# A token tower with a mixture of experts: packed task tables, zero rows and late weights on other queues, eight more products before the first keys

**Profile.** One profiled execution on the slowest core, in us unless ns is written; L12 is line 12 of the kernel. 1 busy time (PEld: TensorE's weight loads), 2 busy tenths in 40 slices (PEclk: granted clock), 3 DMA queues, 4 the chain that ended last, 5 costly groups with the idle time before them and its releaser, 6 DMA issues.

```text
span 370.3 us, 10161 instructions
## 1 busy us (share of the span) xinstructions
PE 277.0 (75%) x2498; PEld 229.3 (62%) x2498; DVE 260.2 (70%) x1011; ACT 169.5 (46%) x492; POOL 179.0 (48%) x323
## 2 busy tenths in 40 slices
PE   4978888999888823224669998699959997899500
PEld 1745656676665612113527998699949996799500
DVE  5766244589899697878605888488847885788546
ACT  2454633667767445101114665366535664466200
POOL 7023510202575777777501655247835864588400
PEclk9695969999999675555569999999998999999955
DMA  3899999900011111159996543134423343231096
GB/s 57 167 349 354 349 352 273 231 5 0 25 61 38 53 51 52 51 147 212 206 201 185 139 118 89 39 87 111 106 50 79 98 107 79 67 102 47 28 350 218
DMA packets 64364, 49.38 MB, mean 133 GB/s; under 512 B 7417, under 2 KB 60216, under 8 KB 64312
## 3 DMA queue, kind: packets, MB, share of 16 engines
q1 hardware_dynamic: 53386, 36.45, 37.5%
q0 software_dynamic: 4096, 8.53, 7.3%
q10 hardware_dynamic: 6830, 3.79, 4.7%
HBM read 30.46 MB, written 18.29 MB: 132 GB/s over the span
## 4 chain that ended last, share of the span: by engine, by line
PE 62%; DVE 20%; issue 6%; ACT 4%; DMA 3%; DVEq 2%; ACTq 1%; POOL 1%; SPq 0%; POOLq 0%
PE scores L856 8%; PE routed L866 8%; PE context L866 7%; PE turned L856 4%; PE projected L856 4%; PE scores L849 4%; PE scores L670 4%; PE scores L687 3%; DVE h L1613 3%; PE context L704 2%; PE scores L877 2%; PE scores L690 2%; PE projected L641 2%; DMA experts<-expert_outputs 1%; DVEq L1602 1%
## 5 line engine op out<-in xcount | busy, mean ns | idle before, releaser
L1140 ACT ACTIVATE stage_area<-scores,stage_area 128x128 f32<-128x128 f32 x128 | 47.0, 367 | 62.7 <-PE scores L856 58.3
L517 POOL DMA_INDIRECT dispatched_rows<-experts,pick_row x64 | 63.7, 995 | 24.8 <-issue 17.6
L549 POOL DMA_INDIRECT expert_outputs<-stage_area,block_rows_i x64 | 64.2, 1002 | 18.6 <-POOL block_rows_i L547 17.5
L856 PE MATMUL scores<-stage_area 128*128 128x128 f32 x256 | 52.8, 288 | 5.7 <-DVE stage_area L1565 5.6
L1134 ACT COPY stage_area<-experts 128x258 f32 x128 | 50.8, 398 | 8.6 <-DVE stage_area L1569 6.5
L856 PEld LDWEIGHTS scores<-stage_area 128*128 128x128 f32 x256 | 40.6, 198 | 7.7 <-DVE stage_area L1565 7.2
L1565 DVE COPY stage_area<-scores 128x128 f32<-128x128 f32 x128 | 35.9, 280 | 13.4 <-PE scores L849 13.4
L866 PE MATMUL routed<-experts,stage_area 128*128 x256 | 39.9, 279 | 3.9 <-ACT stage_area L1140 3.9
L544 POOL TENSOR_TENSOR rows_done<-block_rows,no_row 128x1 f32<-128x1 f32 x64 | 12.5, 196 | 56.2 <-DVE stage_area L1582 54.2
L866 PE MATMUL context<-experts,stage_area 128*128 x256 | 39.6, 277 | 0.0
L849 PE MATMUL scores<-ident,stage_area 128*128 128x128 f32 x128 | 35.2, 275 | 4.1 <-issue 4.1
(11 more groups left out here) (266 smaller groups left out, 591.5 us busy)
## 6 DMA issues: line engine op xcount, KB each, us to landing
experts<-in_L_ffn_W_dram SPq DMA_DIRECT2D x12, 1024.0 KB, 11.9
stage_area<-dispatched_rows SPq DMA_DIRECT2D x128, 66.0 KB
dispatched_rows<-pad_rows SPq DMA_DIRECT2D x4, 1056.0 KB
experts<-expert_outputs SPq DMA_DIRECT2D x4, 1024.0 KB, 8.9
dispatched_rows<-pad_rows SPq DMA_DIRECT2D x41, 66.0 KB
experts<-in_L_ffn_W_dram SPq DMA_DIRECT2D x2, 896.0 KB, 11.3
dispatched_rows<-pad_rows ACTq DMA_DIRECT2D x24, 66.0 KB
experts<-in_L_ffn_W_dram SPq DMA_DIRECT2D x10, 128.0 KB, 2.5
```

The lines of the kernel that those rows point to most:

```text
L517: nc.gpsimd.indirect_dma_start(x_rows, bass.IndirectOffsetOnAxis(ap=pick_row[:, c % 2, q, j:j + 1], axis=0), payload[:, c % 2, q, j, :], N ...
L549: nc.gpsimd.indirect_dma_start(y_rows, bass.IndirectOffsetOnAxis(ap=block_rows_i[:, b:b + 1], axis=0), y_blocks[:, b, :], None).then_inc(s ...
L856: nc.tensor.matmul(h_bank[k][t % 2][:, 0:128], w1[:, k, :], xT_t[:, t % 2, :], start=True, stop=True).then_inc(s(f"h_ps{k}"), 1)
L1140: nc.scalar.activation(hT_t[:, t % 2, 0, :], h_bank[0][t % 2][:, 0:128], ACT.Relu, bias=w_now[:, t % W_BUFS, FF:FF + 1]).then_inc(s("hT0"), 1)
```

**Timings so far.**

| | before |
|---|---|
| time, median of 3 runs | 370.43 us (369.68 to 370.84) |
| the profiled execution: time, span | 372.32 us, 370.3 us |
| PE busy | 277.0 us (75%) |
| DVE busy | 260.2 us (70%) |
| ACT busy | 169.5 us (46%) |
| POOL busy | 179.0 us (48%) |
| chain that ended last | PE 62%, DVE 20%, issue 6%, ACT 4%, DMA 3% |
| mean granted PE clock | 0.852 of full speed |

**Task.**

```
h = tok_ref(ids)                                   # 16 x 128 x 128, layer norm at the end
h = h + attn_ref(layernorm(h))                     # softmax(QK^T/4) V, out projection, layer norm
x = layernorm(h)
c1 = top 2 of 8 groups, softmax of the two         # x @ g1
c2 = top 2 of 8 experts in each group, softmax     # x @ g2[g]
y[e] = relu(x @ W1[e] + b1[e]) @ W2[e] + b2[e]     # 64 experts, 128 -> 256 -> 128
h = h + sum over the 4 picked experts of c1 * c2 * y[e]
```

**Patch.**

- Tables: four experts' numbers are packed into one word (6 bits each, 32 words), three blocks' numbers into one word (7 bits each, 43 words). Each engine loads its words once, ahead of task 0, and takes a task's number out with a shift and a mask. DVE packs the words with eight small operations more.
- Pads: SP writes 32, ACT 32. ACT issues 24 of its own ahead of the first bias copy and eight behind the last.
- Biases: `combT` and the two banks of `scores` are doubled, and PE turns the next chunk before it multiplies the present one.
- Late weights: all 18 halves by SP, twelve among the first sixteen row loads and six behind them, none by ACT; PE and ACT wait for them at task 48 and not at 16.
- PE: 14 products of constants ahead of task 0 in place of 26, and eight new ones between the first queries and keys and the first scores.

```diff
@@ -71,13 +71,16 @@
     NB = N * PICKS // P
     NT = NE + NB
     RING = 16
-    TURN = 32
-    WARM, SPINS = 5, 26
+    EXPERT_WORDS, EXPERT_BITS = 32, 6
+    BLOCK_WORDS, BLOCK_BITS = 43, 7
+    EXPERTS_FULL = 48
+    FIRST_ROWS = 4
+    WARM, SPINS = 5, 14
     W_BUFS = 4
     PR = 8
-    BY_SP = 5
+    BY_SP = 4
+    PADS_EARLY = 3
     LATE = 9
-    SOONER = 4
     assert T == P and D == P and FC == 2
     x_rows = nc.dram_tensor("dispatched_rows", [NE * REGION + P, ROWLEN], F32, kind="Internal").ap()
@@ -192,8 +195,8 @@
         wide = [take([P, CH, NE]) for i in range(2)]
         pick_max = take([P, HB, P])
-        again(BLOCKS + TILES)
-        combT = take([NE, 512])
+        again(BLOCKS + TILES - 2 * P)
+        combT = take([NE, 2, 512])
         again()
         weighed = take([P, 3, NE])
@@ -215,11 +218,13 @@
         x_t = take([P, RING, ROWLEN])
         xT_t = take([P, 2, P])
         hT_t = take([P, 2, FC, P])
-        tab_e = take([1, P], I32)
+        tab_e = take([1, EXPERT_WORDS], I32)
         tab_r = take([1, P], I32)
-        tab_b = take([1, P], I32)
+        tab_b = take([1, BLOCK_WORDS], I32)
         pad_at = take([1, NE], I32)
         block_last = take([1, NB], I32)
+        word_e = take([1, EXPERT_WORDS])
+        word_b = take([1, BLOCK_WORDS])
         y_in = experts[:].rearrange("p e w -> p (e w)")[:, 0:N * PICKS].rearrange("p (c n) -> p c n", c=NCH)
@@ -343,7 +348,16 @@
                               ).then_inc(s("experts_late"), 16)
         TABLES = 5
-        LATES = 4 + 2 * (LATE - SOONER)
+        LATES = 2 * LATE
+
+        def field(eng, words, t, bits, top):
+            k, last = t // len(words), (NT - 1) // len(words)
+            v = eng.snap(words[t % len(words)], min_val=0, max_val=top << (bits * last))
+            if k:
+                v = v >> (bits * k)
+            if k < last:
+                v = v & ((1 << bits) - 1)
+            return nc.s_assert_within(v, 0, top, skip_runtime_bounds_check_because="the word was packed from numbers not over top")
         block = ctx.enter_context(nc.Block())
@@ -403,10 +417,13 @@
                 sp.wait_ge(s(f"dispatched{k}"), 16 * PICKS * sum(ROUTED[k::2]))
             sp.wait_ge(s("combine"), RC)
             for r in range(RING):
+                if r == RING - 2:
+                    sp.wait_ge(s("bias_ps"), NCH)
                 rows_in(0, r)
-                k = r - (RING - 2 * (LATE - SOONER))
-                if k >= 0:
-                    late_half(sp, NE - LATE + SOONER + k // 2, k % 2)
+                if r >= FIRST_ROWS:
+                    late_half(sp, NE - LATE + (r - FIRST_ROWS) // 2, (r - FIRST_ROWS) % 2)
+            for k in range(RING - FIRST_ROWS, 2 * LATE):
+                late_half(sp, NE - LATE + k // 2, k % 2)
             sp.wait_ge(s("padded_rest"), 16 * (NE - 2 * PR))
             with sp.Fori(1, NT // RING) as it:
                 sp.load(row_regs, tab_r[0:1, bass.ds(it * RING, RING)])
@@ -811,6 +828,7 @@
             pe.wait_ge(s("emb_done"), CH)
             pair_turned(0).then_inc(s("xT_ps"), 1)
             queries_keys(0)
+            spin(8)
             for n in range(LATEST):
                 batch(n)
@@ -825,24 +843,27 @@
             nc.tensor.matmul(RB[0:1, 384:384 + NB], ones[:, 0:1], block_le[:], start=True, stop=True
                              ).then_inc(s("tab_ps"), 1)
+            def combine_turned(c):
+                pe.wait_ge(s("combine"), c + 1)
+                ge(pe, "combT", c - 1)
+                for q in range(CH):
+                    ins = nc.tensor.transpose(scores[0:NE, 2 * (c % 2), 128 * q:128 * q + 128],
+                                              combine[:, c * CH + q, :], ident[:])
+                ins.then_inc(s("combT_ps"), 1)
+
             def biases(c):
-
-                pe.wait_ge(s("combine"), c + 1)
-
-                ge(pe, "combT", c)
+                pe.wait_ge(s("combT"), c + 1)
+                ge(pe, "bias_added", c - 1)
                 for q in range(CH):
-                    ins = nc.tensor.transpose(scores[:, 0, :][0:NE, 128 * q:128 * q + 128], combine[:, c * CH + q, :], ident[:])
-                ins.then_inc(s("combT_ps"), 1)
-                pe.wait_ge(s("combT"), c + 1)
-                ge(pe, "bias_added", c)
-                for q in range(CH):
-                    ins = nc.tensor.matmul(scores[:, 1, :][:, 128 * q:128 * q + 128], combT[:, 128 * q:128 * q + 128], b2_sb[:],
-                                           start=True, stop=True)
+                    ins = nc.tensor.matmul(scores[:, 1 + 2 * (c % 2), 128 * q:128 * q + 128],
+                                           combT[:, c % 2, 128 * q:128 * q + 128], b2_sb[:], start=True, stop=True)
                 ins.then_inc(s("bias_ps"), 1)
+            combine_turned(0)
             for c in range(NCH):
+                if c + 1 < NCH:
+                    combine_turned(c + 1)
                 biases(c)
-
             def task_in(t):
                 pe.wait_ge(s(f"tile_loaded{t % RING}"), 16 * (t // RING + 1))
@@ -867,11 +887,11 @@
                                            start=(k == 0), stop=(k == FC - 1))
                 ins.then_inc(s("y_ps"), 1)
-            regs = [pe.alloc_register(f"expert_p{r}") for r in range(TURN)]
+            regs = [pe.alloc_register(f"expert_p{r}") for r in range(EXPERT_WORDS)]
             pe.wait_ge(s("table_ready"), TABLES)
             pe.wait_ge(s("experts_in"), 16 * 2 * -(-(NE - LATE) // E))
             pe.wait_ge(s("bias_added"), NCH)
-            pe.load(regs, tab_e[0:1, 0:TURN])
+            pe.load(regs, tab_e[0:1, :])
             pe.wait_ge(s("nearly_sent"), 1)
             for i in range(SPINS):
                 nc.tensor.matmul(scores[:, 2, :], ones[:], ones[:].unsqueeze(1).broadcast_to([P, 4, P]), start=True,
@@ -883,9 +903,7 @@
             task_in(2)
             task_up(1)
             for t in range(1, NT):
-                if t % TURN == 0:
-                    pe.load(regs, tab_e[0:1, t:t + TURN])
-                if t == RING:
+                if t == EXPERTS_FULL:
                     pe.wait_ge(s("experts_late"), 16 * LATES)
                 if t + 2 < NT:
                     task_in(t + 2)
@@ -1101,34 +1119,37 @@
             def combT_copy(c):
                 act.wait_ge(s("combT_ps"), c + 1)
-                ge(act, "bias_ps", c)
-                nc.scalar.copy(combT[:], scores[0:NE, 0, :]).then_inc(s("combT"), 1)
+                ge(act, "bias_ps", c - 1)
+                nc.scalar.copy(combT[:, c % 2, :], scores[0:NE, 2 * (c % 2), :]).then_inc(s("combT"), 1)
             act.wait_ge(s("table_ready"), 1)
-            regs = [act.alloc_register(f"expert{r}") for r in range(TURN)]
+            regs = [act.alloc_register(f"expert{r}") for r in range(EXPERT_WORDS)]
+
+            def pads(k):
+                lo = (BY_SP + k) * PR
+                act.load(regs[0:PR], pad_at[0:1, lo:lo + PR])
+                for r in range(PR):
+                    row = act.snap(regs[r], min_val=0, max_val=NE * REGION - P)
+                    act.dma_start(x_rows[bass.ds(row, P), :], pad_rows[:]).then_inc(s("padded_rest"), 16)
+
+            for k in range(PADS_EARLY):
+                pads(k)
             for c in range(NCH):
                 combT_copy(c)
-                if c < NCH - 1:
-                    lo = BY_SP * PR + c * PR
-                    act.load(regs[0:PR], pad_at[0:1, lo:lo + PR])
-                    for r in range(PR):
-                        row = act.snap(regs[r], min_val=0, max_val=NE * REGION - P)
-                        act.dma_start(x_rows[bass.ds(row, P), :], pad_rows[:]).then_inc(s("padded_rest"), 16)
+            for k in range(PADS_EARLY, NE // PR - BY_SP):
+                pads(k)
             act.wait_ge(s("table_ready"), TABLES)
             act.wait_ge(s("experts_in"), 16 * 2 * -(-(NE - LATE) // E))
             act.wait_ge(s("b1T"), 2 * FC)
-            act.wait_ge(s("dispatched0"), 16 * PICKS * sum(ROUTED[0::2]))
-            for g in range((NE - LATE) // E, G):
-                weights_in(act, g, max(0, NE - LATE - g * E), min(E, NE - LATE + SOONER - g * E), "experts_late")
-            act.wait_ge(s("dispatched1"), 16 * PICKS * sum(ROUTED[1::2]))
+            for k in range(2):
+                act.wait_ge(s(f"dispatched{k}"), 16 * PICKS * sum(ROUTED[k::2]))
             nc.scalar.copy(experts[:, NE - LATE:NE, FF:FF + FC], b1_late[:]).then_inc(s("b1_late_here"), 1)
             AHEAD = W_BUFS - 1
             def w1_copy(t):
-                e = act.snap(regs[t % TURN], min_val=0, max_val=NE - 1)
-
+                e = field(act, regs, t, EXPERT_BITS, NE - 1)
                 ge(act, "hT0", t - W_BUFS + 1)
                 ge(act, "hT1", t - W_BUFS + 1)
                 nc.scalar.copy(w_now[:, t % W_BUFS, :], experts[:, bass.ds(e, 1), 0:FF + FC].squeeze(1)
@@ -1140,17 +1161,15 @@
                 nc.scalar.activation(hT_t[:, t % 2, 0, :], h_bank[0][t % 2][:, 0:128], ACT.Relu,
```

(36 more changed lines are left out.)

**Predicted.** PE was taken to bound the 128 tasks, between 196 and 350 us. Sum: 370.4 - 12.9 - 3.5 - 0.5 + 1.4 = 354.9 us; predicted 355 us, range 351 to 360 us.

**Effect.** The edit saved 3.9% of the run time.

The changed kernel takes 355.88 us, median of 4 runs (354.13 to 358.19), beside 370.63 us for the kernel before (369.68 to 370.99): a ratio of 0.961, 95% interval 0.9539 to 0.968.

What follows compares the result with a forecast made beforehand.

Steps and rivals of the forecast that it cites:

- The main cause: At tasks 32, 64 and 96: register loads go, and with them PE's waits of 5.2, 4.1 and 3.6 us, together 12.9 us.
- the start of the tasks: Ahead of task 0: earlier last bias and fewer products bring 4 to 5 us, of which 3.5 us were counted.
- the last bias 2 us earlier: Ahead of task 0: biases follow one another closely though the first copy comes later; last bias done about 2 us earlier.
- 12 products fewer: Ahead of task 0, behind the last bias: 14 products on PE take 2 to 3 us less than 26.
- The decoding: In each task: shifts and masks on PE, ACT and DVE, expected mostly to hide in DVE's spare time; charged 1.4 us.
- The way to a slower kernel: In the 128 tasks: decoding holds PE or DVE back 0.15 us each, 19 us, giving about 372.7 us; chance of slower 0.02.
- The eight products ahead of the first scores: In PE's 1.77 us wait for the first keys: they fill it, and a better clock behind may be worth 0.5 us.

**Why the prediction came out, and where it was wrong.**

The forecast was 355 us and the kernel took 355.88 us. The main cause was named rightly. That the sum came so close is in part luck: the start of the tasks missed by 4.0 us, and the tasks themselves gained 3.5 us more than was counted.

**The main cause is the register loads inside the tasks.** Before, every engine loaded 32 registers at tasks 32, 64 and 96, and PE stood still meanwhile. With the numbers packed into words these loads are gone, and the 128 tasks take 136.6 us in place of 151.6 us: 15.0 us, where the whole span fell by 13.9 us. With the packed tables as the only change to the kernel before, the tasks take 137.1 us; with everything but them, 149.9 us.

**That term was forecast at 12.9 us, and the tasks became 15.0 us shorter; the difference is mostly the clock behind one pause.** The forecast counted PE's waits alone, 5.2, 4.1 and 3.6 us for three releasers over the three pauses, and these waits are all gone. Behind the second pause of the kernel before PE also ran on at a lower clock: granted 0.57 from 277 to 281 us, an estimated 4.00 x (1 - 0.57) = 1.7 us. Behind the first and the third pause the clock was 1.00. It was 1.00 behind all three in two kernels that keep the pauses, have all the rest of the change and differ in eleven unused words; their tasks took 149.9 and 149.5 us, 13.3 and 13.0 us more than in the changed kernel. So the pauses are worth about 13 us, as forecast, and the rest belongs to a fall of the clock that only one of nine pauses in three profiled executions has behind it. Whether the other executions of the kernel before have it no run shows. The Trainium skill, "TensorE: Matmul & The Clock Gate", section "What's actually happening", says that "the default state is throttled, and activity releases the throttle". The trace agrees in so far as the clock was 0.57 behind a pause of PE and 1.00 again from 281 us on, when PE had resumed.

**The start of the tasks was forecast 3.5 us sooner and was 0.5 us later.** This is the step that failed. From the first operation of the table stage, in which DVE works out the tables, to task 0 the kernel before took 39.97 us, the changed one 40.44 us. The forecast added the last bias 2 us earlier and 12 products fewer. The products did their part: from the last bias to task 0 it is 7.5 us in place of 9.5 us. The last bias, counted from the table stage, came 2.4 us later. The cause stands in none of the terms. The packed tables are shorter, so the table behind them, which says where the zero rows (the pads) go, moved from word 384 to word 203, counted from the start of the experts' table. Each load of eight registers from it now takes 2.0 to 2.8 us, where one took 0.37 us. SP and ACT do such a load ahead of every eight pads, and ACT's bias copies stand behind three of them. With five unused words ahead of that table and nothing else changed, the stage takes 35.49 us, 4.5 us less than before: the last bias is done 28.1 us behind the stage's first operation in place of 30.5 us, about 2 us earlier as forecast, and the rest is the products. The kernel then takes 351.31 us, a ratio to before of 0.945 in place of 0.961 (the intervals just touch). So the forecast's 4 to 5 us for the start, of which it counted 3.5, were there to be had. The reverse shows it too: in the kernel with everything but the packed tables, eleven unused words ahead of the table of pad rows make the stage 41.7 us in place of 35.8 us. There only the profiled executions show it; the medians, taken on two chips, differ by 0.0017 in their ratio to before. Why the address matters to a load stays open.

**The new order of the pads was a gain, not a cost.** Eight pads after each of the first three copies again and 40 by SP, with all else as changed, made the stage 43.57 us in place of 40.44 us. The time, 360.26 us, is 0.969 of before in place of 0.961, with intervals that overlap. This holds with loads of about 2 us, which then stand between the copies; with loads of 0.37 us the order was not changed by itself. I had come to suspect the pads ahead of the copies after seeing the two traces, since ACT's first copy was 10 us late; that run refuted it.

**The decoding was charged 1.4 us and cost nothing that shows.** From 230 to 300 us PE is busy for 69.94 of 70.00 us, though DVE's busy share has risen to 9.1 us in ten from 8.5 us. The way to a slower kernel, 0.15 us lost in each task, did not come about, as PE stayed the limit.

**The eight products ahead of the first scores were given 0.5 us, for a better clock behind them.** No row stood for this size, and no run shows it: without them the time relative to the kernel before is the same, 0.961, with an interval of some 3 us to either side. The first scores are 0.81 us long with them and 1.10 us without, but also 0.81 us in the kernel that has only the packed tables and no such products.

Against the fall of 13.9 us in the span, where the forecast had 15.5 us, the errors add up thus: 2.1 us more in the tasks and 1.4 us less for the decoding, against 4.0 us lost at the start, 0.5 us at the products, 0.6 us by which the table stage began later in the changed kernel's profiled execution, and 0.1 us behind the tasks.

**What to carry to other kernels.**

Where every engine loads registers in the middle of a stretch that TensorE bounds, count the pauses, look at the granted clock behind each of them, and pack what is loaded so that one load ahead of the stretch will do. When a table's length changes, look at what lies behind it: a register load from the next table can become several times as long though none of its instructions changed, so keep the start of such tables where it was, or a multiple of 16 words from there, as it was here where the loads were short. If a later stage starts late though all its inputs seem cheaper, compare the duration of the same instruction in both traces before suspecting the new order of the work.

**What the runs showed of the hardware.**

- A load of eight registers from on-chip memory took 0.37 us where its table began 384 words behind the experts' table, and 1.8 to 2.9 us at 203 and 395 words. At 208 words the first pad followed the write of the table after 1.15 us, as at 384 words, against 2.3 to 2.4 us at the other two. Both good offsets of the table are multiples of 16, but the load of 0.37 us began at the table's entry 56, so at word 440, a multiple of 8 and not of 16; smaller multiples were not tried. The Trainium skill, "Runtime: NRT & Kernel Launch", section "Instruction fetch mechanics", states about 200 ns per register for loads of registers, which by the page's section "Terms" come from HBM; here, from on-chip memory, it is 46 ns per register (0.37 / 8) in the good case and 258 ns (2.06 / 8) in a bad one.
- The stretch from the first attention scores to the table stage takes about 128.2 us in three profiled executions (the kernel before, the changed one and the one without the eight products) and 125.7 to 125.9 us in the five others, without regard to the parts of the change. The granted clock from 52 to 60 us tells them apart: 0.78, 0.74 and 0.72 in the three long ones, 1.00 in all five short ones. Below the changed kernel, then the same with five words more (window; busy us of PE, PEld, DVE, ACT and POOL; granted clock, DMA share, GB/s):

```profile
52.00:60.00 8.00, 7.04 (x100) 5.35 (x100) 2.09 (x6) 3.59 (x11) 0.45 (x1) 0.74 1.15 320
52.00:60.00 8.00, 7.03 (x120) 4.98 (x119) 3.07 (x12) 4.21 (x13) 0.90 (x2) 1.00 1.15 322
```

What decides it stays open. A comparison of two single executions carries this spread of 2.4 us, so stages were compared above and not whole spans.
